# Zeros around the borders in four parts at the steps 1 to 4, the first scatters held behind them, and the last group's gates ahead of the fifteenth's ranks

### What does this kernel compute?

```python
def cond(x, cat_ids, W, b):                      # W: 32 x 256 x 256
    return jnp.einsum('bti,bio->bto', x, W[cat_ids]) + b[cat_ids][:, None, :]

def ffn(x, gate_w, We):                          # gate_w: 8 x 256, We: 8 x 256 x 256
    logits = jnp.einsum('btd,ed->bte', x, gate_w)
    top_val, top_idx = jax.lax.top_k(logits, 2)
    top_w = jax.nn.softmax(top_val, axis=-1)
    y_all = jnp.einsum('btd,edm->btem', x, We)
    x_experts = jnp.take_along_axis(y_all, top_idx[..., None], axis=2)
    return jnp.sum(x_experts * top_w[..., None], axis=2)

def reference(x, itok_B_0_30, L0_cond_W, L0_cond_b, L0_ffn_gate_w, L0_ffn_We):
    return x + ffn(cond(x, itok_B_0_30, L0_cond_W, L0_cond_b), L0_ffn_gate_w, L0_ffn_We)
```

### Which lines change?

The one copy of zeros, issued ahead of the steps, becomes four copies of a quarter of the borders each, issued by ScalarE's queue at its steps 1, 2, 3 and 4, behind the x load of that step. GpSimd waits for all four at its step 5 and then issues the scatters of groups 1 to 4, which it held back; before, it waited for the one copy at step 1 and scattered each group at the step after it. `DENSE_AT` has a bank for step 13 too, and `LATE` goes from 2 to 1, so that one dense bank and not two is computed after the table of slots is known. In the last step the gates of group 15 are computed ahead of the ranks of group 14.

```diff
@@ -17,9 +17,9 @@
 
 
 DENSE = (0, 5)
-DENSE_AT = {2: 1, 3: 1, 4: 1, 5: 1, 6: 1, 7: 1, 8: 1, 9: 1, 10: 1, 11: 1, 12: 1}
-
-LATE = 2
+DENSE_AT = {2: 1, 3: 1, 4: 1, 5: 1, 6: 1, 7: 1, 8: 1, 9: 1, 10: 1, 11: 1, 12: 1, 13: 1}
+
+LATE = 1
 RING = 8
 AHEAD = 4
 WRING = 3
@@ -60,6 +60,9 @@
 
     WE_AT = (0, 1)
     WE_STEP = E // len(WE_AT)
+
+    ZEROS_AT = (1, 2, 3, 4)
+    ZERO_PARTS = len(ZEROS_AT)
     assert K * P == D and BT * T == P and TILES == G * GROUPS and K == 2 and GROUPS - 1 in SPARSE
     assert SLOTS <= NS and NROWS == PAIRS * SIDE and RW == 2 * D + 4 and SIDE >= ST * P and PAIRS % 2 == 0
 
@@ -415,13 +418,18 @@
             for g in range(GROUPS + 1):
                 if g == 1:
                     constants()
-                    pool.wait_ge(bordered, 16)
                 if g in SPARSE:
                     numbers(g)
-                if g - 1 in SPARSE:
+                if g - 1 in SPARSE and g > ZEROS_AT[-1] + 1:
                     keep(g - 1)
                 if g in SPARSE and g < GROUPS - 1:
                     count(g)
+                if g == ZEROS_AT[-1] + 1:
+
+                    pool.wait_ge(bordered, 16 * ZERO_PARTS)
+                    for h in SPARSE:
+                        if h < g:
+                            keep(h)
 
             def write(s):
                 pool.wait_ge(summed, s + 1)
@@ -444,6 +452,13 @@
 
                     act.wait_ge(kept[g % RING], kept_ahead(g))
                 act.dma_start(rows[:, g % RING, :, D:2 * D], x_g[g]).then_inc(x_in[g % RING], 16)
+
+            def zero_borders(n):
+                at = slice(n * BORDERS // ZERO_PARTS, (n + 1) * BORDERS // ZERO_PARTS)
+                around = rows_dram.rearrange("(m r) w -> r m w", r=2 * SIDE)[SIDE - P // 2:SIDE + P // 2, at]
+                if n == 0:
+                    act.wait_ge(zeros_ok, 1)
+                act.dma_start(around, zeros[:].unsqueeze(1).to_broadcast([P, at.stop - at.start, RW])).then_inc(bordered, 16)
 
             def x_copy(g):
                 act.wait_ge(turned, g + 1)
@@ -495,9 +510,6 @@
                                  ACT.Copy).then_inc(gatef_ok, 1)
             for g in range(2, AHEAD):
                 load_x(g)
-            act.wait_ge(zeros_ok, 1)
-            act.dma_start(rows_dram.rearrange("(m r) w -> r m w", r=2 * SIDE)[SIDE - P // 2:SIDE + P // 2],
-                          zeros[:].unsqueeze(1).to_broadcast([P, BORDERS, RW])).then_inc(bordered, 16)
             for g in range(-1, GROUPS):
                 if g + 2 < GROUPS:
                     x_copy(g + 2)
@@ -509,6 +521,8 @@
                 if 0 <= g:
                     if g + AHEAD < GROUPS:
                         load_x(g + AHEAD)
+                    if g in ZEROS_AT:
+                        zero_borders(ZEROS_AT.index(g))
                     exp_second(g)
                 if g in WE_AT:
                     for e in range(WE_AT.index(g) * WE_STEP, (WE_AT.index(g) + 1) * WE_STEP):
@@ -902,10 +916,12 @@
                     cond(g + 1)
                 if g == 0:
                     pe.wait_ge(gatef_ok, 1)
-                if g - 1 in SPARSE:
+                if g - 1 in SPARSE and g < GROUPS - 1:
                     ranks(g - 1)
                 if 0 <= g:
                     gates(g)
+                if g - 1 in SPARSE and g == GROUPS - 1:
+                    ranks(g - 1)
                 if g + 1 < GROUPS:
                     back(g + 1)
                 for _ in range(DENSE_AT.get(g, 0)):
```

### What does the profiler show before the change?

One profiled execution on the slowest core, in us unless ns is written; L12 is line 12 of the kernel. 1 busy time (PEld: TensorE's weight loads), 2 busy tenths in 40 slices (PEclk: granted clock), 3 DMA queues, 4 the chain that ended last, 5 costly groups with the idle time before them and its releaser, 6 DMA issues.

```text
span 228.3 us, 6066 instructions
## 1 busy us (share of the span) xinstructions
PE 192.3 (84%) x1553; PEld 163.8 (72%) x1553; DVE 151.7 (66%) x680; ACT 60.0 (26%) x133; POOL 95.6 (42%) x170
## 2 busy tenths in 40 slices
PE   2624399899999999999686899999999999999910
PEld 1312256577777777777464799999999999999900
DVE  1301049976767666666877678888888888888830
ACT  3104048335333333333100222222222222222100
POOL 7200001454314444444730056565656556565650
PEclk9999999999999999999887999999999999999985
DMA  5999999899999999993336867777777787761000
GB/s 151 285 386 397 369 325 319 225 290 359 298 347 287 301 349 295 353 355 114 140 139 185 279 195 233 216 212 227 225 214 235 208 224 206 220 164 29 5 0 0
DMA packets 31234, 53.43 MB, mean 234 GB/s; under 512 B 4719, under 2 KB 11485, under 8 KB 31202
## 3 DMA queue, kind: packets, MB, share of 16 engines
q1 hardware_dynamic: 20018, 33.97, 49.1%
q0 software_dynamic: 4880, 11.09, 12.8%
q10 hardware_dynamic: 6304, 7.99, 10.9%
HBM read 37.73 MB, written 18.83 MB: 248 GB/s over the span
## 4 chain that ended last, share of the span: by engine, by line
PE 64%; DMA 14%; DVE 6%; SPq 5%; issue 4%; ACT 1%; POOL 1%; POOLq 1%
PE ps_exp L882 32%; PE ps_cond L801 9%; DMA rows<-x_dram 9%; PE ps_exp L857 6%; DMA w_sb<-W_dram 5%; PE ps_gate L821 5%; SPq L285 2%; PE ps_turn L784 2%; SPq L280 2%; PE ps_back L812 2%; PE ps_back L866 2%; PE ps_cond L866 2%; PE ps_cond L794 2%; PE ps_turn L866 2%; POOL out_dram L429 1%
## 5 line engine op out<-in xcount | busy, mean ns | idle before, releaser
L429 POOL DMA_INDIRECT out_dram<-acc,index x55 | 54.1, 984 | 49.4 <-issue 30.7
L882 PE MATMUL ps_exp<-we_hi,s_hi 128*128 x220 | 66.2, 301 | 1.0 <-DVE s_lo L736 1.0
L882 PE MATMUL ps_exp<-we_hi,s_lo 128*128 x220 | 61.5, 280 | 0.0
L882 PE MATMUL ps_exp<-we_lo,s_hi 128*128 x220 | 61.5, 279 | 0.0
L801 PE MATMUL ps_cond<-w_sb,x_turn 128*64 128x256 f32 x256 | 36.0, 411 | 11.2 <-DMA w_sb<-W_dram 10.9
L411 POOL DMA_INDIRECT rows_dram<-rows,place x28 | 27.6, 984 | 37.7 <-DVE place L600 33.5
L882 PEld LDWEIGHTS ps_exp<-we_hi,s_hi 128*128 128x128 f32 x220 | 41.5, 189 | 1.3 <-issue 1.2
L882 PEld LDWEIGHTS ps_exp<-we_lo,s_hi 128*128 128x128 f32 x220 | 41.6, 189 | 0.0
L882 PEld LDWEIGHTS ps_exp<-we_hi,s_lo 128*128 128x128 f32 x220 | 41.4, 188 | 0.0
L759 DVE SCALAR_TENSOR_TENSOR acc<-ps_exp,slot_rows 128x256 f32<-128x256 f32 x55 | 26.6, 484 | 14.3 <-PE ps_exp L882 14.3
L801 PEld LDWEIGHTS ps_cond<-w_sb,x_turn 128*64 128x64 f32 x256 | 18.0, 146 | 20.2 <-DMA w_sb<-W_dram 13.1
(11 more groups left out here) (139 smaller groups left out, 294.3 us busy)
## 6 DMA issues: line engine op xcount, KB each, us to landing
w_sb<-W_dram SPq DMA_DIRECT2D x64, 256.0 KB
slot_rows<-rows_dram SPq DMA_DIRECT2D x55, 258.0 KB
rows<-x_dram ACTq DMA_DIRECT2D x16, 256.0 KB, 6.6
rows_dram<-zeros ACTq DMA_DIRECT2D x1, 3612.0 KB, 21.3
we_f<-We_dram SPq DMA_DIRECT2D x8, 256.0 KB, 10.4
out_dram<-acc,index POOLq DMA_INDIRECT x55
out_dram<-acc_d SPq DMA_DIRECT2D x4, 128.0 KB
rows_dram<-rows,place POOLq DMA_INDIRECT x28
```

Of the source, the lines that this page charges most:

```text
L429: pool.indirect_dma_start(out_rows, bass.IndirectOffsetOnAxis(ap=index[:, s % OUTS:s % OUTS + 1], axis=0), acc[:, s % OUTS, 1, :], None, b ...
L882: last = nc.tensor.matmul(ps_exp[n % BANKS][:, half * D:(half + 1) * D], h[:, j, k], w[:, k, bass.ds(c, D)], start=first, stop=(k == K - 1 ...
```

### How fast was the old version?

| what | value |
|---|---|
| median time of 3 runs | 230.39 us (229.78 to 230.73) |
| the profiled execution's own time | 229.99 us |
| its span | 228.3 us |
| TensorE matmuls busy | 192.3 us (84%) |
| VectorE busy | 151.7 us (66%) |
| ScalarE busy | 60.0 us (26%) |
| GpSimd busy | 95.6 us (42%) |
| copy of zeros (3,612 KB), issue to landing | 21.3 us, issued at 6.1 |
| moved by DMA | 53.43 MB, mean 234 GB/s |
| granted TensorE clock, mean | 0.969 |

### Faster or slower?

Change in run time: +1.9%.

| | before | changed |
|---|---|---|
| median time of 10 runs each | 230.81 us | 237.84 us |
| ratio changed / before | | 1.0187, 95% interval 1.0128 to 1.0245 |
| the profiled execution's own time | 229.99 us | 243.00 us |
| span | 228.3 us | 241.3 us |
| granted TensorE clock, mean | 0.969 | 0.918 |

The changed kernel's times lie far apart (233.19 to 250.34 us) and the ratio leaves the longest runs out, while the medians differ by 7.03 us (3.0%); the profiled execution, at 243.00 us, is one of the long ones, so it shows more loss than either figure. One run of the kernel before took 389.77 us, which hardly moves its median.

What follows compares the result with a forecast made beforehand. DMA engines were taken to bound the kernel up to 28 us. Sum: 230.4 - 7 + 1.5 + 6.7 - 0.7 - 0.3 = 230.6, less about 1 for later x waits: 229.6 us, range 225.0 to 233.8.

Steps and rivals of the forecast that it cites:

- The slots' stage: After the steps, where the slots' matmuls run; the forecast's sum has no term for its length.
- Earlier weights, 7 us: Start: without the zeros' copy, the second group's weights land near 19.5 us, not 26.3; gain about 7 us.
- Later x loads in steps 1 to 4, 1.5 us: Steps 1 to 4: zeros return as four 0.9 MB parts while DMA engines are 0.82 busy or more; 1.5 us charged.
- The chain to group 9's load, a loss of 6.7 us: Steps: group 9's x load waits for group 1's scatters, these for the fourth zeros part; 18.5 us in all, loss 6.7.
- the way I named as the strongest to the other side: Last zeros part and held scatters queue behind the weights; ninth load comes 4 us later still; kernel takes 233.5 us.
- Later x waits: Behind the stall, emptier DMA queues give back about 1 us in later waits for x.
- The end of the steps, 1.0 us won: One dense bank behind the slots' list saves 2.1 us, costs 1.4 in step 13; gates first save 0.3.
- moving the gates: Last step: gates before ranks save VectorE's wait of 0.27 us.

### Why was the prediction wrong?

The forecast was 229.6 us, within half a per cent of before, in a range of 225.0 to 233.8; the kernel took 237.84 us, at a ratio of 1.0187 (1.0128 to 1.0245). The main cause is that the zeros were late and scatters of the first groups were held behind them: this part of the change alone took 240.66 us (ratio 1.0215), the rest of it alone 230.60 (0.9970), and the whole change with one copy at step 0, so that the program held nothing, 231.59 (1.0038). It costs in two places. The stall before group 9's x load I had in the sum, but too small: 10.6 us lost and not 6.7. The slots' stage I had put at no change, and in the profiled execution, 13.0 us longer in span than before, it and what follows took 10.2 us more. Neither half does this alone: with the scatters held and the zeros early the kernel took 238.82 us (1.0327), all of the loss in the steps and none in the slots, and with the zeros late and nothing held 234.78 (1.0067).

- **Earlier weights, 7 us.** Right in kind, and more than forecast: TensorE began on the second group's weights at 17.12 us instead of 26.36, 9.2 us earlier.
- **Later x loads in steps 1 to 4, 1.5 us.** This held roughly: the x load of step 4 was issued 8.67 us ahead, so 0.6 us of the lead was lost. The cost of zeros ahead of x loads in one queue is real, though: with one copy at step 0 group 5's load took 20.18 us, and with the four parts a step earlier the x load of group 6 was issued 3.8 us later than in the changed kernel and the kernel took 238.12 us.
- **The chain to group 9's load, a loss of 6.7 us.** The mechanism was right, the term too small. From the x load of step 4 to the turn of group 9 I had 18.5 us (8 for the last zeros, 2.5 to issue two scatters, 2.5 for them to land, 5.5 for the load). It was 22.4 (45.72 to 68.10): 9.8 until the first scatter started at 55.56, 1.5 until the second started at 57.09, 4.6 until that had landed, 6.4 for the load. The loss is 10.6 us. The 8 and the 2.5 for landing had no row behind them, and the 5.5 for the load lay below the 6.80 us that the same load took before. In the way I named as the strongest to the other side, 4 us more here made about 233.5 us. The load did come 3.9 us later than in my sum; whether that was for queueing behind the weights, no run separated. The time went beyond it all the same.
- **TensorE's clock was missing.** TensorE worked 0.63 of 8 us during the stall. Over the next 8 us its granted clock was 0.51, where before it was 1.00, and from group 9's turn to group 10's took 7.39 us instead of 5.70: 1.7 us more, which no term had. Later x waits gave back 0.6 us, not 1.
- **The end of the steps, 1.0 us won.** It brought 0.2: the dense bank in step 13 cost 1.3 us and the path from there to the first slot was 1.5 shorter. The one late bank ran at the lower clock level (granted clock 0.50) and took 2.94 us, so 1.66 of the 4.60 us for two banks was saved and not 2.1, and moving the gates saved 0.15 us (from one gating to the next 3.43 us, before 3.58), not 0.27. With this part alone the kernel took 230.60 us, against 230.75 for the kernel before beside it.
- **The slots' stage was put at no change, and this is the larger miss.** The terms above add up to a first slot 2.8 us late (131.18 against 128.37), and I took it for given that the slots, whose code the change leaves alone, would take as long as before. In the profiled execution TensorE began 632 matmuls in the first 80 us of that stage where it had begun 689, at a granted clock of 1.00 both times. The same was seen in all five kernels that had zeros late and scatters held behind them (614 to 632) and in none of the six others (687 to 689): not with four parts up front, not with a late copy alone, not with scatters held alone, not with the new end of the steps, not with the changed program and nothing held.

What joins late zeros with held scatters to the slots' stage stays open. The traces show where time is lost, in pauses in which no engine starts an instruction (seven of 0.3 to 1.0 us in the changed kernel, 4.2 us in all) and in shorter delays, not what causes them; no run took a pause away by itself. How the 7.0 us between the medians divide is not settled either: in the profiled execution, which took 243.00 us, 2.8 us were lost before the first slot and 10.2 behind its start. With the four parts a step earlier an execution of 238.15 us lost 0.9 us before the first slot and 7.3 behind its start.

### What carries over to other kernels?

When a transfer is moved to a quieter time, follow what waits for it through the ring buffers: here zeros held scatters, scatters held a buffer, and the buffer's next load was wanted the moment it landed, so a gain of 9.2 us at the start came back as a loss of 10.6 us at one step, plus the clock. A big copy in a queue that also carries loads wanted at once can hold them up until it has landed: with the one copy of 3.6 MB at step 0 the load behind it took 20.18 us. So the order within a queue belongs in the sum. And measure the stages that the change does not touch: the count of matmuls in a fixed window told at once which kernels had the second loss.

### What did the runs show that I had not expected?

- **Other engines stood still during a row of indirect scatters.** With scatters held alone, ScalarE stood still for 5.01 us and VectorE for 2.92 us during GpSimd's row of scatters (issued from 56.1 to 66.2 us), with no releaser on this core named; the kernel took 238.82 us against 231.29. The same was seen with the four parts one step earlier (3.91 and 2.90 us) and with three parts at steps 0 to 2 (4.75 and 2.64 us). It is not true of every moment of such a row: in the changed kernel ScalarE and VectorE worked from 62.1 us on while GpSimd issued scatters until 65.65. The trace's records of single transfers have a load of 8 KB of instructions that begins at 67.34 us and takes 0.31, just before ScalarE went on at 67.71, which would fit a wait for instructions. With the four parts one step earlier such a load (64.20 us, 0.31) ended just before ScalarE went on at 64.53, but with three parts none began after 54.60 and before ScalarE went on at 56.73. The cause was not tested.
- **Pauses of the whole core, the first at the same slot.** In the five kernels with zeros late and scatters held, some slots' matmuls began 2.8 to 3.2 us after those of the slot before instead of 1.6. The first of these was the seventeenth slot in each of them (2.8 to 3.0 us after the sixteenth), though their slots' stages had begun at different times, from 127.26 to 135.32 us; in the others no slot after the first took over 1.75 us.
- **In the steps, holding alone costs more than holding behind late zeros.** The first slot began 7.0 us late with early zeros and held scatters, and 2.8 us late with both.
